# A new order of the same operations on four engines in a two-layer graph kernel

## The diff under test

The same operations are issued in another order, on TensorE, ScalarE, VectorE and GpSimd. Within a step: `rows` and `transpose_h(g + 1, 3)` go one projection later; ScalarE's copies and normalisations are ordered anew; `double_lo`, an addition that `gram` needs, is done for g+1 at the end of step g and no longer inside the step of its own group; VectorE's `lo_hT(g + 1, 1)` and both `gather_z` now stand behind `diagonals`; GpSimd runs both `scale_z` ahead of `columns`. The last step (`g = NG - 1`) has a new order too.

```diff
--- before.py
+++ after.py
@@ -473,10 +473,10 @@
                 transpose_h(g + 1, 2)
                 gram(g)
                 project(g, 9)
+                project(g, 10)
                 transpose_h(g + 1, 3)
-                project(g, 10)
+                project(g, 11)
                 rows(g)
-                project(g, 11)
 
             def rows_of_t(s, i):
 
@@ -566,8 +566,8 @@
             project(g, 0)
             project(g, 1)
             project(g, 2)
+            transpose_k(g - 1)
             project(g, 3)
-            transpose_k(g - 1)
             project(g, 4)
             project(g, 5)
             project(g, 6)
@@ -642,36 +642,36 @@
                 if tail:
                     copy_kt(g - 1)
                 evict(g, 3)
+                normalise_h(g + 1, 0)
                 evict(g, 4)
-                normalise_h(g + 1, 0)
                 evict(g, 5)
                 normalise_h(g + 1, 1)
+                evict(g, 6)
+                hi_hT(g + 1, 0)
+                evict(g, 7)
+                normalise_h(g + 1, 2)
                 copy_hT(g + 1, 0)
-                evict(g, 6)
-                normalise_h(g + 1, 2)
-                evict(g, 7)
-                hi_hT(g + 1, 0)
-                if tail:
-                    normalise_out(g - 1, 0)
                 hi_hT(g + 1, 1)
                 copy_hT(g + 1, 1)
+                copy_p(g)
+                evict(g, 8)
+                hi_hT(g + 1, 2)
+                evict(g, 9)
+                normalise_h(g + 1, 3)
                 copy_hT(g + 1, 2)
-                evict(g, 8)
-                copy_p(g)
-                normalise_h(g + 1, 3)
+                copy_hT(g + 1, 3)
+                if tail:
+                    normalise_out(g - 1, 0)
+                hi_hT(g + 1, 3)
                 if tail:
                     normalise_out(g - 1, 1)
-                copy_hT(g + 1, 3)
-                hi_hT(g + 1, 2)
-                hi_hT(g + 1, 3)
-                evict(g, 9)
                 evict(g, 10)
                 if tail:
                     normalise_out(g - 1, 2)
                 exp_g(g)
+                if tail:
+                    normalise_out(g - 1, 3)
                 evict(g, 11)
-                if tail:
-                    normalise_out(g - 1, 3)
 
             def hi_weight(i, c):
                 if i == 0:
@@ -748,22 +748,22 @@
             g = NG - 1
             evict(g, 0)
             evict(g, 1)
-            copy_kt(g - 1)
             evict(g, 2)
             evict(g, 3)
+            copy_kt(g - 1)
             evict(g, 4)
             evict(g, 5)
             evict(g, 6)
             evict(g, 7)
             copy_p(g)
+            exp_g(g)
             evict(g, 8)
-            exp_g(g)
             evict(g, 9)
             evict(g, 10)
+            normalise_out(g - 1, 0)
+            normalise_out(g - 1, 1)
             copy_kt(g)
             evict(g, 11)
-            normalise_out(g - 1, 0)
-            normalise_out(g - 1, 1)
             normalise_out(g - 1, 2)
             normalise_out(g - 1, 3)
             normalise_out(g, 0)
@@ -914,35 +914,35 @@
                 add_y(g + 1, 1)
                 if tail:
                     add_z(g - 1, 0)
+                add_y(g + 1, 2)
                 count_y(g + 1, 0)
+                add_y(g + 1, 3)
                 if tail:
                     add_z(g - 1, 1)
-                add_y(g + 1, 2)
-                double_lo(g)
-                add_y(g + 1, 3)
-                if tail:
+                    add_z(g - 1, 2)
                     count_z(g - 1, 0)
+                    add_z(g - 1, 3)
                     count_z(g - 1, 1)
-                    add_z(g - 1, 2)
-                    gather_z(g - 1, 0)
-                    add_z(g - 1, 3)
                 count_y(g + 1, 1)
+                if tail:
+                    count_z(g - 1, 2)
                 lo_hT(g + 1, 0)
-                lo_hT(g + 1, 1)
-                if tail:
-                    count_z(g - 1, 2)
+                if tail:
                     count_z(g - 1, 3)
                 diagonals(g)
+                if tail:
+                    gather_z(g - 1, 0)
+                    gather_z(g - 1, 1)
                 shift(g)
-                if tail:
-                    gather_z(g - 1, 1)
+                lo_hT(g + 1, 1)
                 turn_p(g)
+                add_p(g)
                 lo_hT(g + 1, 2)
-                add_p(g)
                 lo_hT(g + 1, 3)
                 weigh(g)
                 coefficients(g)
                 combine(g)
+                double_lo(g + 1)
 
             def blocks_of_ident():
                 dve.wait_ge(ident_ready, 2)
@@ -1034,6 +1034,7 @@
             lo_hT(0, 2)
             lo_setup(13)
             lo_hT(0, 3)
+            double_lo(0)
             lo_setup(14)
             lo_setup(15)
 
@@ -1041,31 +1042,30 @@
             for g in range(1, NG - 1):
                 step(g)
             g = NG - 1
-            double_lo(g)
             add_z(g - 1, 0)
             add_z(g - 1, 1)
             count_z(g - 1, 0)
+            count_z(g - 1, 1)
+            gather_z(g - 1, 0)
             diagonals(g)
+            add_z(g - 1, 2)
             shift(g)
-            add_z(g - 1, 2)
             turn_p(g)
             add_p(g)
-            count_z(g - 1, 1)
             weigh(g)
             coefficients(g)
+            add_z(g - 1, 3)
             combine(g)
-            add_z(g - 1, 3)
-            gather_z(g - 1, 0)
             count_z(g - 1, 2)
             count_z(g - 1, 3)
+            gather_z(g - 1, 1)
             add_z(g, 0)
             add_z(g, 1)
-            add_z(g, 2)
-            gather_z(g - 1, 1)
             count_z(g, 0)
             count_z(g, 1)
+            add_z(g, 2)
+            gather_z(g, 0)
             add_z(g, 3)
-            gather_z(g, 0)
             count_z(g, 2)
             count_z(g, 3)
             gather_z(g, 1)
@@ -1115,12 +1115,11 @@
 
             def step(g, tail=True):
                 scale_y(g + 1, 0)
+                scale_y(g + 1, 1)
                 if tail:
                     scale_z(g - 1, 0)
-                scale_y(g + 1, 1)
+                    scale_z(g - 1, 1)
                 columns(g)
-                if tail:
-                    scale_z(g - 1, 1)
 
             pool.memset(ident[:, :], 0.0).then_inc(ident_ready, 1)
             pool.wait_ge(ident_ready, 1)
```

More of the change, by code:

```diff
@@ L644, in step @@
                 evict(g, 3)
+                normalise_h(g + 1, 0)
                 evict(g, 4)
-                normalise_h(g + 1, 0)
                 evict(g, 5)
                 normalise_h(g + 1, 1)
+                evict(g, 6)
+                hi_hT(g + 1, 0)
+                evict(g, 7)
+                normalise_h(g + 1, 2)
                 copy_hT(g + 1, 0)
-                evict(g, 6)
-                normalise_h(g + 1, 2)
-                evict(g, 7)
-                hi_hT(g + 1, 0)
+                hi_hT(g + 1, 1)
+                copy_hT(g + 1, 1)
+                copy_p(g)
[3 more added lines that the diff above has]
+                normalise_h(g + 1, 3)
+                copy_hT(g + 1, 2)
+                copy_hT(g + 1, 3)
                 if tail:
                     normalise_out(g - 1, 0)
-                hi_hT(g + 1, 1)
-                copy_hT(g + 1, 1)
-                copy_hT(g + 1, 2)
-                evict(g, 8)
-                copy_p(g)
-                normalise_h(g + 1, 3)
+                hi_hT(g + 1, 3)
                 if tail:
                     normalise_out(g - 1, 1)
-                copy_hT(g + 1, 3)
-                hi_hT(g + 1, 2)
-                hi_hT(g + 1, 3)
-                evict(g, 9)
                 evict(g, 10)
@@ L671, in step @@
                 exp_g(g)
-                evict(g, 11)
                 if tail:
                     normalise_out(g - 1, 3)
+                evict(g, 11)
             def hi_weight(i, c):
@@ L916, in step @@
                     add_z(g - 1, 0)
+                add_y(g + 1, 2)
                 count_y(g + 1, 0)
+                add_y(g + 1, 3)
                 if tail:
                     add_z(g - 1, 1)
-                add_y(g + 1, 2)
-                double_lo(g)
-                add_y(g + 1, 3)
-                if tail:
+                    add_z(g - 1, 2)
                     count_z(g - 1, 0)
+                    add_z(g - 1, 3)
                     count_z(g - 1, 1)
-                    add_z(g - 1, 2)
-                    gather_z(g - 1, 0)
-                    add_z(g - 1, 3)
                 count_y(g + 1, 1)
-                lo_hT(g + 1, 0)
-                lo_hT(g + 1, 1)
                 if tail:
                     count_z(g - 1, 2)
+                lo_hT(g + 1, 0)
+                if tail:
                     count_z(g - 1, 3)
                 diagonals(g)
+                if tail:
+                    gather_z(g - 1, 0)
+                    gather_z(g - 1, 1)
                 shift(g)
-                if tail:
```

(4 more changed lines are left out.)

## What the kernel has to compute

```python
x = layernorm(x + einsum('bnf,nm->bmf', x, adj * adj) + bias)      # layer 0
z_l = x @ W_lang.T; z_g = x @ W_grav.T; v = x @ W_V.T              # layer 1
zn  = z_l / max(norm(z_l), EPS)
A_l = max(zn @ zn.T, 0) * not_eye
A_g = exp(-max(sq + sq.T - 2 * z_g @ z_g.T, 0) / (2 * sigma ** 2)) * not_eye
K_s = (A_s * adj) / max(sum(A_s * adj), EPS)                       # s = l, g
K   = w * K_l + (1 - w) * K_g          # w = sigmoid(gate_logit)
out = layernorm(x + (K @ v) @ W_O.T)
```

## Where the time went without the edit

| what | value |
|---|---|
| time, median | 595.32 us |
| time of the profiled execution | 595.32 us |
| its span | 593.5 us |
| granted clock of TensorE, mean share of full speed | 0.995 |
| TensorE (PE) busy | 579.6 us, 98% |
| VectorE (DVE) busy | 396.9 us, 67% |
| ScalarE (ACT) busy | 301.5 us, 51% |
| GpSimd (POOL) busy | 129.8 us, 22% |
| waits of TensorE in the whole span | 1.5, 0.9, 0.5 and 0.3 us |

### Profiler output for the unedited kernel

The page is one execution under the profiler, slowest core; times in us unless marked ns, Lnnn a source line. Parts: engine busy times, 40 slices in busy tenths (PEclk is TensorE's granted clock), DMA queues, the critical chain, the costliest instruction groups (busy, mean ns, idle before and its releaser), DMA issues.

```text
span 593.5 us, 9949 instructions
## 1 busy us (share of the span) xinstructions
PE 579.6 (98%) x3713; PEld 450.2 (76%) x3713; DVE 396.9 (67%) x894; ACT 301.5 (51%) x532; POOL 129.8 (22%) x344
## 2 busy tenths in 40 slices
PE   8999999999999999999999999999999999999992
PEld 6887868687886868688686868778686868868780
DVE  4934776757686775757677575768767576767276
ACT  4645446364553636455463636555462645546414
POOL 0202122021222213122222302222221212222013
PEclk9999999999999999999999999999999999999997
DMA  8803031311313131131313022131303110101003
GB/s 292 210 16 71 1 72 36 87 39 53 89 54 72 49 94 38 38 87 55 72 54 89 36 65 61 54 86 54 76 37 93 35 51 18 54 1 53 21 0 142
DMA packets 20783, 38.68 MB, mean 65 GB/s; under 512 B 2176, under 2 KB 2176, under 8 KB 20736
## 3 DMA queue, kind: packets, MB, share of 16 engines
q1 hardware_dynamic: 20736, 38.05, 22.7%
HBM read 21.27 MB, written 16.78 MB: 64 GB/s over the span
## 4 chain that ended last, share of the span: by engine, by line
PE 95%; DVE 3%; DMA 1%; issue 0%; ACT 0%; POOL 0%; SPq 0%; POOLq 0%; DVEq 0%
PE ring L391 65%; PE bank_s L410 10%; PE bank_y L351 3%; PE bank_z L449 2%; PE bank_z L364 2%; PE bank_y L364 2%; PE bank_s L351 2%; PE bank_y L449 2%; PE ring L502 2%; PE ring L525 1%; DMA yT<-in_L_gnn_W_lang_dram 1%; PE bank_s L429 1%; DVE P_turned L838 1%; PE bank_y L422 1%; PE bank_s L502 1%; PE bank_s L525 0%
## 5 line engine op out<-in xcount | busy, mean ns | idle before, releaser
L590 ACT ACTIVATE yT<-ring 128x512 f32<-128x512 f32 x128 | 74.0, 593 | 147.5 <-PE ring L391 147.5
L391 PE MATMUL ring<-hT_hi,T_hi 128*128 128x512 f32 x320 | 128.0, 400 | 0.0
L391 PE MATMUL ring<-hT_hi,T_lo 128*128 128x512 f32 x320 | 125.0, 391 | 0.0
L391 PE MATMUL ring<-hT_lo,T_hi 128*128 128x512 f32 x288 | 112.5, 391 | 0.0
L391 PE MATMUL ring<-M_hi,hT_hi 128*128 128x512 f32 x256 | 105.0, 410 | 0.0
L391 PE MATMUL ring<-M_hi,hT_lo 128*128 128x512 f32 x256 | 100.6, 393 | 0.0
L391 PE MATMUL ring<-M_lo,hT_hi 128*128 128x512 f32 x256 | 100.2, 392 | 0.0
L803 DVE TENSOR_TENSOR hT_lo<-hT,hT_hi 128x512 fp32r<-128x512 f32 x64 | 44.1, 690 | 77.9 <-ACT hT_hi L590 55.4
L391 PEld LDWEIGHTS ring<-hT_hi,T_hi 128*128 128x128 f32 x320 | 60.1, 188 | 23.8 <-issue 12.2
L391 PEld LDWEIGHTS ring<-hT_hi,T_lo 128*128 128x128 f32 x320 | 60.1, 188 | 12.9
L391 PEld LDWEIGHTS ring<-hT_lo,T_hi 128*128 128x128 f32 x288 | 54.2, 188 | 10.2
(11 more groups left out here) (137 smaller groups left out, 811.7 us busy)
## 6 DMA issues: line engine op xcount, KB each, us to landing
x_sb<-in_x_dram SPq DMA_DIRECT2D x32, 512.0 KB, 6.5
out_dram<-h_sb SPq DMA_DIRECT2D x60, 256.0 KB, 2.0
yT<-in_L_gnn_W_lang_dram SPq DMA_DIRECT2D x4, 256.0 KB, 3.5
yT<-in_L_gnn_W_grav_dram SPq DMA_DIRECT2D x1, 1024.0 KB, 7.2
h_sb<-in_L_gnn_W_V_dram SPq DMA_DIRECT2D x1, 1024.0 KB, 10.9
h_sb<-in_L_gnn_W_O_dram SPq DMA_DIRECT2D x1, 1024.0 KB, 12.3
out_dram<-h_sb SPq DMA_DIRECT2D x8, 128.0 KB, 2.3
bias_bc<-in_L_gnn_bias_dram SPq DMA_DIRECT2D x1, 256.0 KB, 8.0
```

Source lines behind the costliest of these rows:

```text
L391: last = pe.matmul(ring[ring_of(g, k)][:, :], a, b, start=n == 0, stop=n == len(terms) - 1)
L590: return act.activation(dst, src, ACT.Copy, scale=scale)
```

## Measured

The edit cost 0.83% of the run time.

| what | value |
|---|---|
| time before, median | 595.22 us (594.91 to 595.49, 4 runs) |
| time after, median | 599.98 us (599.54 to 600.91, 4 runs) |
| ratio | 1.0083, 95% interval 1.0065 to 1.0100 |
| profiled execution, span | 600.10 us, 598.2 us |
| granted clock of TensorE, mean | 0.994 |

What follows compares the result with a forecast made beforehand. TensorE was taken to bound the kernel; 595.3 + 4.9 for the steps - 0.6 at the end gave 599.6 us at the full stall. As the stall could be half that, the forecast was 599.0 us, range 594.6 to 601.5.

Steps and rivals of the forecast that it cites:

- TensorE bounds the kernel, and a wait made in the step counts 14 times: Whole kernel: TensorE busy 98% of the span, its work unchanged; any wait in the 34.15 us step counts some 14 times.
- The fourth subtraction into hT_lo ends 0.35 us too late: VectorE, before the next step's first projection: subtraction ends near 549.15, TensorE asks at 548.80; 14 x 0.35 = 4.9 us lost.
- the 0.35 that was counted for the gathers: VectorE ahead of shift: one more gather of about 0.25 us, plus 0.1 for the one no longer overlapped.
- inv_rep comes near 548.2, in time for rows: GpSimd, both scale_z between squares and columns: inv_rep near 548.2, in time for rows, moved behind the last projection.
- K comes 1 us later but in time: K chain in each step: starts 1 us later, but its TensorE turn, after three projections, still comes after its end.
- The end gains 0.6 us: Last step, after K: one gather and a 0.42 us gap leave VectorE's closing sequence, put at 0.6 us gained.
- The gap of 0.42 us that was to vanish: VectorE's closing sequence after K in the last step: a 0.42 us gap claimed to leave, within the 0.6 us gain.

## Looking back

### Why the direction and the size came out right by luck, and the cause named was wrong

**The main cause.** TensorE waits once a step for inv_rep, the data of its `rows` transposes, because the change makes GpSimd run both scale_z ahead of columns, gives them their data only behind the squares, and puts VectorE's subtractions beside GpSimd's operations, which makes three of these longer by 1.0 us together. In the changed kernel inv_rep was done at 553.58 us where TensorE would have loaded it at 553.14. Over 14 steps a step grew from 34.12 to 34.48 us; that is 5.0 us, of which the end gives 0.2 back, and the kernel lost 4.8. With columns alone put back ahead of the two scale_z, and every other part of the change kept, the kernel took 595.09 us against 595.14 before.

**"TensorE bounds the kernel, and a wait made in the step counts 14 times": right.** The whole loss is such a wait, and the end of the kernel hardly matters (0.20 us).

**"The fourth subtraction into hT_lo ends 0.35 us too late": wrong, the first step that failed.** It was said to move later by 0.98 us, counted from the squares: 0.60 for the subtraction put behind them, the rest for the gathers. Counted from the start of the sum of squares, it ended after 6.77 us before (541.40 to 548.17) and after 7.31 us now (546.01 to 553.32): 0.54 us later, inside the slack of 0.63 that the kernel before had there. The subtraction cost its 0.60. The four small aggregations cost 0.10 ahead of shift, not the 0.35 that was counted for the gathers (shift starts 0.89 us after the sum of squares, 0.79 before), and the 0.16 that the old gather took between shift and the transposes was saved. With columns put back and VectorE's order as changed, the fourth subtraction was over at 547.72 us and the next weights loaded at 547.89: in time.

**"inv_rep comes near 548.2, in time for rows": wrong, the second step that failed, and here lay the time.** Put on the clock of the kernel before (the sum of squares starts 4.61 us earlier there), it came at 553.58 - 4.61 = 548.97, where rows asked at 548.53. The order of the operations was counted well, and 548.2 fits durations as in the profile before, where no subtraction stood beside them. In the changed kernel z_rs took 1.01 us for 0.72, sq_eps 0.54 for 0.24 and inv_rep 0.81 for 0.40, together 1.0 us, which is more than the 0.44 by which inv_rep was late. These are GpSimd operations that start beside a VectorE subtraction with both inputs in SBUF. With one of these inputs read from PSUM instead and no instruction reordered, all three had their short times, their chain took 5.56 us in place of 6.58, inv_rep was done 0.58 us before TensorE asked, and the kernel took 595.87 us against 595.27. The Trainium skill, "SBUF — State Buffer", section "Who interferes with whom", states it: "A DVE instruction with two SBUF inputs contends with a GpSimd instruction that reads SBUF". By that rule inv_rep would be late here and the step longer; the trace agrees, by 0.3 to 0.4 us for each of these three.

The same section of the Trainium skill says that whichever of the two starts first blocks the other. The traces agree in part. With GpSimd's new order alone in the kernel before, inv_rep started 0.03 us ahead of a subtraction and kept its 0.40 us, and the subtraction took 0.91 us for 0.69. But in the changed kernel add_p, which starts while inv_norm runs, took 0.69 us, as it does elsewhere: not every operation that starts second is slowed.

**The three parts are all needed in the changed kernel.** With the gathers put ahead of the squares it took 595.20 us, with one subtraction put back there 595.33, and in both GpSimd kept its new order. With the last two subtractions ahead of add_p it took 596.37: VectorE then stood idle for 0.48 us, sq_eps and inv_rep started in that gap and took 0.24 and 0.40 us, and what was left is a wait for K. Put alone into the kernel before, where rows stands a projection earlier, GpSimd's new order costs more, 605.71 us, and without any of these operations slowed.

**"K comes 1 us later but in time": right.** K_sb was done at 523.92 + 0.42 = 524.34 us and its weight load began at 524.47, with the weighing held up by rows. But of a slack of 1.18 us before (518.66 to 519.84) 0.13 is left, so this path too is near its limit: with add_p behind the last two subtractions TensorE waited for K in each step.

**"The end gains 0.6 us": the sign was right, the term too large.** From the last gram matrix to the end it was 26.65 us before (563.63 to 590.28) and 26.45 now (568.55 to 595.00): 0.20 us. The gap of 0.42 us that was to vanish is still there, at 589.59.

**What was luck.** The sum had 4.9 us for the steps and the loss there was 5.0, but a VectorE stall of 0.35 us a step that was not there stood for a GpSimd stall of 0.36 us that was not forecast. The sum was 599.6 us and the forecast 599.0, for a time of 599.98.

### What to carry to other kernels

Before an operation is moved behind a late event, follow it on every engine to the instruction that waits for it. A slack that is left on one engine says nothing about the next, and a fitting total is no proof of the cause. The duration of a GpSimd operation in a profile holds for its neighbours there: if it starts during a VectorE subtraction of 0.69 us with two SBUF inputs, it took 0.3 to 0.4 us more here. Expect that, or give one input from PSUM if the data is still there. Where a bottleneck engine is at 98%, let the work that is not needed soon (here scale_z) go behind that for which it waits (columns).

### What the runs showed that was not expected

- GpSimd operations as small as 128x4 grow from 0.24 to 0.54 us beside such a subtraction, and the copy of 128x256 from 0.40 to 0.81. inv_norm, a power, took 1.04 us when it started ahead of add_p and 1.32 us when it started during a subtraction, with columns put back.
- The slowing goes both ways. A subtraction took 0.80 us in place of 0.69 when the copy into inv_rep had started 0.15 us ahead of it, and 0.91 us when that was 0.03 us.
- A wait before weight loads is given back in part: of 0.49 us 0.16 came back, as the next load followed after 0.17 us and not 0.33.
- Four bn_aggr ahead of shift cost VectorE 0.10 us: shift starts 0.89 us after the sum of squares with them there, and 0.79 us with both gathers put ahead of the squares.
